# Register loads of edge-tile places in the vector program of the relational layers: one load for four tiles, without the bounds' check

## The edit

The 313 places of a layer are read four at a time (GROUP is 4): at each step that is a multiple of four, one register load of up to four elements of `self.at` into four registers, and the bounds' check is left out for them. `add` gets the register instead of loading it. The first edge tile of a strip is still loaded alone and with its check, but not in the step that uses it: strip 0's before the loop, and strip i + 1's at the end of the step in which `late` is 4 (LOWPIECE), behind `low_piece`, three steps before its use.

```
-                def add(t):
-                    at = dve.value_load(self.at[0:1, t:t + 1], min_val=0, max_val=(SUMS - 1) * SUMW + P - 1)
+                def places_of(g):
+                    tiles = slice(g * GROUP, min((g + 1) * GROUP, ETILES))
+                    _, values = nc.values_load_multi_w_load_instructions(
+                        self.at[0:1, tiles], engines=[mybir.EngineType.DVE], min_val=0, max_val=(SUMS - 1) * SUMW + P - 1,
+                        skip_runtime_bounds_check_because="edge_layout clamps each tile's first node to its drift")
+                    return values
+
+                def add(t, at):
...
+                def first_of(i):
+                    return dve.value_load(self.window[0:1, buckets[i]:buckets[i] + 1], min_val=0, max_val=ETILES - WINDOW)
...
+                following = first_of(0)
...
-                        add(t)
+                        if t % GROUP == 0:
+                            first_nodes = places_of(t // GROUP)
+                        add(t, first_nodes[t % GROUP])
...
-                            at = dve.value_load(self.window[0:1, buckets[i]:buckets[i] + 1], min_val=0, max_val=ETILES - WINDOW)
+                            at = following
                             source_hots(i, at)
                     n = piece_at(t, LOWPIECE)
                     if n is not None:
                         low_piece(n)
+                    if late == LOWPIECE and i + 1 < len(buckets):
+                        following = first_of(i + 1)
```

## The program it belongs to

```
x = x + rgcn(layernorm(x))        # two relational layers, 2500 nodes, 40000 edges, 8 relations
x = x + mixture_0(layernorm(x))   # top 2 of 8 experts
x = x + gcn(layernorm(x))         # three layers over the same edges
x = x + mixture_1(layernorm(x))

def rgcn_layer(x, W, self_w, b):
    xW = einsum('ni,rio->rno', x, W)
    msg = xW[edge_type, src]
    return segment_sum(msg, dst) + x @ self_w + b
```

## Where the time went without the edit

| | us |
|---|---|
| median of 3 runs | 2187.61 (2186.18 to 2188.53) |
| profiled execution, its own time | 2186.49 |
| its span in the trace | 2184.8 |
| first layer: first to last add (line 1293) | 51.5 to 477 |
| second layer: first to last add | 506 to 961 |

### One profiled run, no edit

How to read it: one execution, slowest core, us unless ns; L and a number is a source line. 1 busy time by engine, 2 the same in 40 slices (tenths; PEclk the granted TensorE clock), 3 DMA queues, 4 the chain that set the end, 5 groups by cost and what they waited for, 6 DMA issues and landing times. The chain is left out here.

```text
span 2184.8 us, 38654 instructions
## 1 busy us (share of the span) xinstructions
PE 1859.6 (85%) x11232; PEld 1596.6 (73%) x11232; DVE 1392.7 (64%) x3268; ACT 866.0 (40%) x2015; POOL 903.2 (41%) x859
## 2 busy tenths in 40 slices
PE   2899999896988898983899999499898945999987
PEld 2688778785777777873788888378687945888866
DVE  4777767755777777545566665645455756777755
ACT  4455455525444444410233333345454520333332
POOL 3777777736777766600234343200000001334332
PEclk9999999998999999995899999699999956999999
DMA  6687778756777777747444422457576486224261
GB/s 215 212 263 257 264 239 266 255 208 223 255 248 244 241 242 239 255 160 317 165 121 140 123 45 32 149 191 255 197 251 228 158 297 262 39 40 129 42 215 20
DMA packets 190053, 420.73 MB, mean 193 GB/s; under 512 B 25476, under 2 KB 101232, under 8 KB 185712
## 3 DMA queue, kind: packets, MB, share of 16 engines
q1 hardware_dynamic: 139144, 308.52, 39.1%
q0 software_dynamic: 48096, 106.74, 19.8%
q10 hardware_dynamic: 2568, 2.56, 0.4%
HBM read 256.77 MB, written 113.77 MB: 170 GB/s over the span
## 5 line engine op out<-in xcount | busy, mean ns | idle before, releaser
L1387 PE MATMUL ps<-slots,rows 128*128 128x128 f32 x2504 | 390.2, 285 | 47.4 <-DMA rows<-tab_x,gidx_node 20.3
L1387 PEld LDWEIGHTS ps<-slots,rows 128*128 128x128 f32 x2504 | 366.7, 200 | 83.6 <-issue 31.4
L1416 PE MATMUL ps<-fixed,sums 128*128 128x256 f32 x1280 | 369.0, 402 | 47.7 <-DVE sums L1298 46.4
L1293 DVE TENSOR_TENSOR sums<-sums,ps 128x256 f32 x626 | 263.0, 420 | 206.9 <-PE ps L1387 121.8
L1130 POOL DMA_INDIRECT rows<-tab_h,gidx_node x313 | 311.7, 996 | 153.6 <-issue 82.0
L1130 POOL DMA_INDIRECT rows<-tab_x,gidx_node x313 | 321.7, 1028 | 127.8 <-issue 90.2
L2214 PE MATMUL ps<-ring,halves 128*128 x1128 | 289.2, 406 | 13.4 <-SPq L2176 9.8
L2330 ACT ACTIVATE x_all<-ps 128x512 f32<-128x512 f32 x188 | 113.3, 603 | 459.6 <-PE ps L2233 459.6
L2245 PE MATMUL ps<-ring,halves 128*128 x752 | 281.1, 408 | 4.0 <-DVE halves L2286 4.0
L1416 PEld LDWEIGHTS ps<-fixed,sums 128*128 128x128 f32 x1280 | 223.1, 201 | 68.3 <-DVE sums L1298 52.2
L1223 ACT ACTIVATE slots<-iota,dst_in_bucket 128x128 f32<-128x128 f32 x626 | 199.3, 391 | 152.9 <-PE ps L1387 144.8
(11 more groups left out here) (252 smaller groups left out, 2650.8 us busy)
## 6 DMA issues: line engine op xcount, KB each, us to landing
ring<-split_weights SPq DMA_DIRECT2D x16, 4096.0 KB, 14.9
sums<-fixed SPq DMA_DIRECT2D x80, 576.0 KB, 5.1
split_weights<-fixed SPq DMA_DIRECT2D x176, 256.0 KB
slots<-tab_counts SPq DMA_DIRECT2D x40, 640.0 KB, 4.1
fixed<-in_ffn_units SPq DMA_DIRECT2D x88, 256.0 KB, 3.9
split_weights<-weight_pieces SPq DMA_DIRECT2D x80, 256.0 KB, 2.5
tab_counts<-fixed SPq DMA_DIRECT2D x20, 640.0 KB, 4.9
strip<-tab_counts SPq DMA_DIRECT2D x20, 640.0 KB, 4.1
```

Of the source, the lines that this page charges most:

```text
L1293: v.tensor_tensor(to, to, psS[t % len(psS)][:, 0:KD * P].rearrange("p (s w) -> p s w", w=WIN), ALU.add).then_inc(added, 1)
L1387: last = t_.matmul(psS[t % len(psS)][:, k * P:(k + 1) * P], rows[:, s * D + k * P:s * D + (k + 1) * P], self.onehots[:, h * P:(h + 1) * P] ...
L1416: last = t_.matmul(to, lhs, weights[:, at:at + D], start=(n == 0), stop=(n == PRODUCTS - 1))
```

## Timing with the edit

Run time went down by 2.7%.

The changed kernel takes 2131.28 us in the median of 4 runs (2125.47 to 2134.9), against 2188.07 us (2186.18 to 2194.49) for the kernel before: a ratio of 0.9733, 95% interval 0.9702 to 0.9764. The profiled execution has a span of 2123.7 us, 61.1 less than before: the two layers are 64 us shorter, from the first add to the end of the last, and the rest of the program, which the change does not touch, took 3 us more.

What follows compares the result with a forecast made beforehand. PE's idle time, mostly made by DVE's sequencer and costing clock too, above POOL's floor; 27 us in the second layer plus 9 in the first, 36 us, off 2186.5 gives 2150.5, with the median 1.1 higher 2151 us; range 2132 to 2180.

Steps and rivals of the forecast that it cites:

- rival A: Both relational layers reach POOL's pace, about 411 and 408 us; 62 us go, giving 2125 us; chance 0.14.
- signs listed for the profile after: DVE issue time under 25 us, second-layer merge waits under 20, clock 0.95 or more, POOL's mean issue within 0.05 of 1.03.
- what reaches the end: Both layers: of 269 us sequencer time saved by grouping, most is hidden; 27 us reach the second layer, 9 the first.
- (1): Second layer, PE's waits: 1.0 us off each of 15 merge waits, 0.5 off each of 7 one-hot waits, 18.5 us.
- (2): Second layer, PE's granted clock: half of the 32 us lost to the low clock comes back, 16 us.
- (3): Second layer: 7 us taken off because DVE's engine fills the sampled chain without idle time, hiding the sequencer's time.
- (4): First layer: 20 us from waits and clock, POOL's floor leaves 14, waits for single gathers leave 9.
- Chains: DVE chains ending PE's waits hold two loads with checks, afterwards none; each sheds at least 0.62 us.
- The moved strip load at 0: Strip's register load on DVE, 80 in all: moved and not saved, 0 us, with 5 us either way on the end.
- B: PE's waits stay because DVE's engine fills the chains; only issue waits go, likeliest 3 us, 2184 us; chance 0.12.
- C: Slower: DVE's shorter gaps hold up POOL's gather issues, above 1.13 us in the mean; mostly 2200 us; chance 0.04.
- D: The load of four on DVE is split or costs over 2.5 us; nothing or a small loss, 2190 us; chance 0.03.

Runs made afterwards that it cites:

- lumped kernel: Kernel before, all register loads and bounds' checks kept, but those of four tiles together ahead of the group's first add; strip's load in its old place: 2333.49 us, ratio 1.0669.
- check-only kernel: Kernel before with single register loads for each tile, but without their bounds' check: 2140.74 us, ratio 0.9792.

## Review

### Why the prediction was off, point by point

**What bounds the kernel** was read rightly: PE's idle time made by DVE's sequencer, paid for twice through the clock, with POOL's pace below it. The sign and the places were right, the size was not: rival A, to which I gave 0.14, is what happened. The signs listed for the profile after (one load for four tiles, issue time, merge waits, clock, POOL's mean) all came true, but rival A would have shown them too; only the lengths of the layers, 417 and 429 us forecast, 407 and 410 measured, told the two apart.

**The step that failed** is "what reaches the end". Its terms, with what they measured. (1) Second layer, waits: 18.5 us forecast; the merge waits lost 19.6 and the one-hots' 5.9, together 25.5. (2) Clock: 16 forecast; by the windows the lost share fell from 7% of 456 to 2% of 411, from 32 to 8 us, so 24, and by PE's busy time, 399.9 to 379.6 us, 20. Halving it was the error: waits of 2.1 us became waits of 0.9 (12.5 / 14), with the longest at 1.2 us, and most of the low clock went. In the kernel before, 13 stretches at 1.2 GHz begin in this layer, 54.6 us together, and nine of them come behind a wait of PE of over 2 us; afterwards 3 begin, 10.2 us together. The forecast had shown one such wait. (3) The discount of 7 us because one chain showed no idle time: nothing of it appeared. The layer got 45.6 us shorter instead of 27, and the three terms, 7, 4 to 8 and 7 us too small, make up the difference. (4) First layer: 9 forecast, 18.4 measured. I had let the wait for single gathers, which did grow from 8.7 to 24.7 us, eat a third of the 14 us to POOL's floor. Waits for rows cost nothing once POOL sets the pace: they are the slack that shows it. The floor itself was read wrongly, too. The 4.9 us that I took off as waits of POOL for PE are

```profile
POOL rows L1130 <- PE ps L1387: 4.9, 16, 0.3
```

sixteen ordinary gaps of 0.3 us. With them POOL took 1.33 us a tile, 416 us for 312 tiles, so that it ran through the whole first layer without a stop even before the change. After the change it took 1.32 us, 411 us, since the mean issue came down from 1029 to 1012 ns. That my 411 is what POOL then needed is luck: the two errors of 5 us cancel. Most of the rest, 12 us, lies at the end: the last add ended 18.4 us after the start of the last gather (458.7 to 477.1) and now ends 6.1 us after it (453.6 to 459.7). That POOL then paces the layer is shown by the kernel with fewer gathers.

**Chains.** That the gain comes because no load stands between the bucket's result and its merge is refuted as a rule by the lumped kernel, which has that property and loses 146 us, although its merge waits fell. What the runs support is cover: engine work in hand against sequencer work between.

**Costs.** Load of four: between 0.31 and 1.23 us, middle taken; measured 0.345, the lower end. By the figure of the Trainium skill, page "Runtime: NRT & Kernel Launch", section "Instruction fetch mechanics", it would have been 0.8. The page means registers loaded from HBM, while the places lie in SBUF, so the figure was not one for this load; the measured 0.345 us decides. The check, which I treated as one saving among several, is the largest single part: alone it brings 47 us. But the parts don't add up: grouping alone, checks kept, brings 34, the move alone 18.5, and the three together 57, because POOL's pace cuts off what goes beyond it. The moved strip load at 0 was wrong: on top of the missing check it brings some 6 us, by the ratios, and on top of check and grouping some 11. It goes with a shorter load in the new place and, in the first layer, with faster gathers on POOL: with the move alone their excess beside the source one-hots fell from 15.1 to 7.5 us. Why the load is shorter and how its place bears on the gathers was not tested; both causes stay open.

**The rivals.** B (waits stay) is refuted by the merge waits. C (POOL slower) did not come in the changed kernel, 1012 and 1001 ns against 1029 and 997, but that DVE's operations set POOL's pace shows in the kernel with narrow source one-hots; and in the check-only kernel, where the gathers took 1032 ns in both layers, the second layer's are slower than before. D: the load of four is one instruction of 345 ns.

### What to carry to other kernels

Register loads and bounds' checks are invisible in an engine's busy share; look for idle time that ended with "issue", and compare the sequencer's time between two instructions with the engine work queued behind it. Leave out a check where the value is safe without it, and don't gather register work into one place unless it becomes shorter by that: four loads and checks side by side, 2.6 us, lost 146 us here, while one load with four checks, by estimate 1.4 us, still gained 34 over the kernel before and lost 14 to the same kernel without the checks. When a stage has a second engine close behind, work out its pace and give the forecast the chance of reaching it. Look at how long the single waits of that engine are: waits as short as its ordinary gap mean that it already runs without a stop, and what is left to win then is how far the other engines trail behind it. And where waits are followed by a low clock, shorter waits can give back more of it than their share: here merge waits went from 2.1 to 0.9 us each, and the granted clock of that layer from 0.93 to 0.98.

### What the runs showed of the hardware that was not expected

One more register in a load costs little: 308 ns for one, 345 ns for four (medians), though 617 ns for eight. Single loads vary from 296 to 1591 ns in the same program, and the same load had a median of 654 ns in one place and 319 ns in another. Four checks behind one another stayed four pairs of 190 and 23 ns (medians). With 2.6 us of register work at a stretch DVE's engine ran dry after some 0.8 us of queued work. Gathers issued by POOL took 0.94 us at least and 1.0 to 1.03 us in the mean, and the mean moved with what DVE ran beside them: 1012 ns with source one-hots for six edge tiles, 985 ns with those for one.
